# Nine slots of each layer's gather fetched row by row from SyncE's queue instead of by GpSimd

## The diff under test

In every layer nine fixed slots, one in every fifth bin from bin 7 on (slots 116, 196, 278, 360, 440, 522, 604, 686 and 766), are left out of POOL's gathers. SP fetches each of them with 128 plain DMAs, one for each row, into one of two side buffers outside the ring (`row_home`, taken in turn). The address of each row is loaded into SP's registers from a list of offsets, in values, that DVE makes once from the sorted list (`list_row_slots`) and rescales for layers 2 and 3 (`scale_row_slots`). The 128 rows go in four chunks of 32; the stores of the layer stand between the chunks where `STORED_AT` puts them. A DMA reads two values more than a row in layers 0 and 1, one more in layer 2. PE, and DVE in layer 3, wait for the side buffer (`rows_in`) before they use such a slot. The seven semaphores of `norm_steps` go; `link` does their work.

```diff
+ROW_BINS = [range(7, T - 1, 5)] * 4
+ROW_CHUNK = 32
+ROW_AHEAD = 12
+ROW_PACE = 10
+STORED_AT = (92, 170, 0, 170)
+ROW_READS = (WS + 2, WS + 2, D + 1, HW)
+def row_slot(b):
+    return b * BIN + 2 * (b // CB + 1)
...
+            def row_chunk(layer, at, part):
+                s, q, width, reads = ROW_SLOTS[layer][at], at % 2, ROW_WIDTHS[layer], ROW_READS[layer]
+                if part == 0 and at < 2:
+                    sp.wait_ge(sem["table_in"], TABLE_IN[layer])
+                    sp.wait_ge(sem["row_known"], layer + 1)
...
+                if part == 0 and at >= 2:
+                    sp.wait_ge(sem["summed"], row_slot_summed(layer, ROW_SLOTS[layer][at - 2]))
+                _, found = nc.values_load_multi_w_load_instructions(
+                    row_ids[layer % 2 if layer < 2 else 0][s % CH:s % CH + 1, part * ROW_CHUNK:(part + 1) * ROW_CHUNK],
...
+                for i, first in enumerate(found):
+                    e = part * ROW_CHUNK + i
+                    row = flat[bass.ds(first, reads)].rearrange("(a d) -> a d", a=1)
+                    sp.dma_start(home[e:e + 1, :], row).then_inc(rows_in[layer][q], 16)
+            def rows_among(layer, store):
+                j = 0
+                for at, s in enumerate(ROW_SLOTS[layer]):
+                    for part in range(ROW_PARTS):
+                        begins = s - ROW_AHEAD - (ROW_PARTS - part) * ROW_PACE
+                        while store is not None and j < NJ and STORED_AT[layer] + j * R <= begins:
+                            store(j)
+                            j += 1
+                        row_chunk(layer, at, part)
...
+                        pool.wait_ge(sem["row_known"], layer + 1)
...
+                    if s in ROW_SLOTS[layer]:
+                        continue
                     pool.indirect_dma_start(
...
+                    parts = ring_slot(layer, r, k, j)
+                    if g * G + j in ROW_SLOTS[layer]:
+                        pe.wait_ge(*rows_landed(layer, g * G + j))
+                        parts = row_operand(layer, ROW_SLOTS[layer].index(g * G + j) % 2)
+                    add_parts(slot_sum(j), chosen, parts).then_inc(sem["summed"], 1)
...
+            def list_row_slots(n):
+                chosen = cols[0:CH, 0:UC]
+                if n == 0:
+                    link(v.tensor_scalar(chosen, iota[0:CH, 1:UC + 1], cols[0:CH, 39:40], None, ALU.is_equal))
+                mine = row_sum[n][0:CH, :]
+                for c in range(UC):
+                    names = unit_rows[n][0:CH, c, :, 0]
+                    link(v.tensor_scalar(mine, names, chosen[:, 0:1], None, ALU.mult) if c == 0 else
+                         v.scalar_tensor_tensor(mine, names, chosen[:, c:c + 1], mine, ALU.mult, ALU.add))
+                v.tensor_scalar(row_ids[n][0:CH, :], mine, float(N_NODES - 1), float(WS), ALU.min,
+                                ALU.mult).then_inc(sem["row_known"], 1)
...
-                step(b, ins)
+                link(ins)
```

More of the change, by code:

```diff
@@ L98 @@
 assert NJ == SITERS
+ROW_BINS = [range(7, T - 1, 5)] * 4
+ROW_CHUNK = 32
+ROW_PARTS = P // ROW_CHUNK
+ROW_AHEAD = 12
+ROW_PACE = 10
+STORED_AT = (92, 170, 0, 170)
+ROW_WIDTHS = (WS, WS, D, HW)
+ROW_READS = (WS + 2, WS + 2, D + 1, HW)
+def row_slot(b):
+    return b * BIN + 2 * (b // CB + 1)
+ROW_SLOTS = [[row_slot(b) for b in bins] for bins in ROW_BINS]
+assert UC == BIN // 2 - 1 and all(s % BIN and s < SLOTS for slots in ROW_SLOTS for s in slots)
 RING_TILE = T - R3
@@ L230, in bin_ended, with gathers_in, gathers_until @@
     return [b for b in range(T) if last_work(b * BIN + BIN - 1) // G == g]
-def ring_uses(layer, n):
-    return sum(len(range(n, GROUPS, RINGS[i])) for i in range(layer) if n < RINGS[i])
+def gathers_in(layer, g):
+    return sum(s not in ROW_SLOTS[layer] for s in range(g * G, g * G + G))
+def gathers_until(layer, g):
+    n = g % RINGS[layer]
+    before = sum(gathers_in(i, h) for i in range(layer) if n < RINGS[i] for h in range(n, GROUPS, RINGS[i]))
+    return before + sum(gathers_in(layer, h) for h in range(n, g + 1, RINGS[layer]))
 def ring_place(layer, g):
@@ L441, in gnn_program, with row_home, row_operand @@
         meta = [meta_src, meta_dst, meta_src, meta_src]
+        row_sum = [ewW[:, n * P:(n + 1) * P] for n in range(2)]
+        row_ids = [rows.bitcast(I32) for rows in row_sum]
+        def row_home(layer, q):
+            if layer < 2:
+                return wide_parts[:, q * SLOTS3:q * SLOTS3 + WS + 2]
+            if layer == 2:
+                return ZT[:, q * HW:q * HW + D + 1]
+            return (ZT[:, 2 * G * P:2 * G * P + HW], W[:, 0:2, :].rearrange("p k d -> p (k d)")[:, 0:HW])[q]
+        def row_operand(layer, q):
+            return [row_home(layer, q)[:, i * D:(i + 1) * D] for i in range(2 if layer < 2 else 1)]
+        assert 2 * G * P + HW <= T * HW - R3 * HW and 2 * HW <= T * HW - R * HW
         LW = 1 + G
@@ L546, in gnn_program @@
         scattered2 = [ctx.enter_context(nc.semaphore(f"scattered2_{i}")) for i in range(SG)]
+        rows_in = [[ctx.enter_context(nc.semaphore(f"rows_in{i}_{q}")) for q in range(2)] for i in range(4)]
         attr_in = [ctx.enter_context(nc.semaphore(f"attr_in{i}")) for i in range(AR)]
@@ L580, in ring_filled_3 @@
             n = h % RG3
-            return gathered[n], 16 * G * (ring_uses(3, n) + h // RG3 + 1)
+            return gathered[n], 16 * gathers_until(3, h)
         def tiles(view, b, nt):
@@ new lines, in rows_among @@
+            def rows_among(layer, store):
[7 more added lines that the diff above has]
+                        row_chunk(layer, at, part)
+                if store is not None:
+                    for j in range(j, NJ):
+                        store(j)
@@ L1875, in bin_lanes @@
                 link(v.tensor_copy(cols[:, 34:35], whole))
+                link(v.tensor_scalar(whole, whole, 1, None, ALU.arith_shift_right))
+                link(v.tensor_copy(cols[:, 39:40], whole))
                 link(v.tensor_scalar(cols[:, 35:36], cols[:, 34:35], 0.0, None, ALU.is_equal))
@@ L2056, in _ @@
             take_list(0)
+            list_row_slots(0)
             def select(layer, r, k):
@@ L2139, in pass_on, with row_stats @@
                 dve.sem_inc(sem["stats_may"], 1)
-            def row_stats(n, step, b, s, rows):
+            def row_stats(n, b, s, rows):
                 pass_on()
@@ L2173, in rows_0 @@
                     ins = v.tensor_tensor(place(acc3, j, i), place(acc3, j, i), x, ALU.add)
-                step0(j, ins)
-                row_stats(0, step0, j, job_norms(0), [place(acc3, j, i) for i in range(len(rows))])
+                link(ins)
+                row_stats(0, j, job_norms(0), [place(acc3, j, i) for i in range(len(rows))])
             def scales_0(j):
-                one_over(0, step0b, j, job_norms(0), in_job(j), j + ROWS[0])
+                one_over(0, j, job_norms(0), in_job(j), j + ROWS[0])
             def parts_0(j):
@@ L2467, in rows_3 @@
                 rows = pair(Xf, j)
-                step3(j, v.scalar_tensor_tensor(rows, rows, SLOPE, rows, ALU.mult, ALU.max))
-                step3(j, v.tensor_tensor(rows, rows, pair(ACC, j), ALU.add))
-                row_stats(4, step3, j, job_norms(4), [place(X, j, i) for i in range(in_job(j))])
+                link(v.scalar_tensor_tensor(rows, rows, SLOPE, rows, ALU.mult, ALU.max))
+                link(v.tensor_tensor(rows, rows, pair(ACC, j), ALU.add))
+                row_stats(4, j, job_norms(4), [place(X, j, i) for i in range(in_job(j))])
             def scales_3(j):
-                one_over(4, step3b, j, job_norms(4), in_job(j), j + ROWS[3])
-            weight_step = norm_steps("job_w", 2)
+                one_over(4, j, job_norms(4), in_job(j), j + ROWS[3])
             def attend_round(i):
```

96 lines of the change are left out of this document (58 added, 38 removed).

## What the kernel has to compute

```python
edge_index = stack([src, dst])
x = ln(x + segment_sum((x @ W0.T + b)[dst], src))          # layer 0
agg = segment_sum(x[src], dst); z = relu(((1+eps)*x+agg) @ W1 + b1) @ W2 + b2
x = ln(x + relu(ln(z + x) * gamma + beta))                 # layer 1
agg = segment_sum(w_edge * x[dst], src)
x = ln(x + bn_relu(bn_relu(((1+eps)*x+agg) @ W1 + b1) @ W2 + b2))   # layer 2
h = lrelu(x @ w_W + w_b)                                   # layer 3: attention over the edges of src
alpha = segment_softmax([h[src], h[dst], lrelu(attr @ ew_W + ew_b)] @ a_W + a_b)
x = ln(x + lrelu(segment_sum(alpha * h[dst], src)))
```

## The kernel as it stood

| | us |
|---|---|
| three runs | 5307.81, 5319.09, 5320.76 (median 5319.09) |
| profiled execution, device time | 5308.59 |
| its span from first to last instruction | 5306.7 |
| POOL busy in the span | 3806.2 (72%) |
| DVE busy | 3589.8 (68%) |
| PE busy | 3050.4 (57%) |
| layers' gathers, first to last start | 1058.9 to 2041.5, 2067.0 to 3051.6, 3090.0 to 4072.1, 4251.8 to 5251.8 |

### Its profile

The page is one execution under the profiler, slowest core; times in us unless marked ns, Lnnn a source line. Parts: engine busy times, 40 slices in busy tenths (PEclk is TensorE's granted clock), DMA queues, the critical chain, the costliest instruction groups (busy, mean ns, idle before and its releaser), DMA issues.

```text
span 5306.7 us, 59918 instructions
## 1 busy us (share of the span) xinstructions
PE 3050.4 (57%) x13382; PEld 2432.0 (46%) x13382; DVE 3589.8 (68%) x11838; ACT 1581.5 (30%) x4870; POOL 3806.2 (72%) x3977
## 2 busy tenths in 40 slices
PE   5777776233333343545555546556666757777775
PEld 4555554133333333444444434444444545555554
DVE  9998998355555555666666645555554678888887
ACT  4222222000000000000000022222222657787876
POOL 7777777777777776777777757777775077777774
PEclk9998998556655665676676678887877978888988
DMA  4222222077777776777777723333332133434332
GB/s 117 74 79 78 77 76 71 20 214 221 225 221 221 225 222 192 213 216 215 216 215 214 217 88 104 105 105 105 105 106 80 44 102 106 112 110 112 110 112 74
DMA packets 304984, 732.53 MB, mean 138 GB/s; under 512 B 87490, under 2 KB 115353, under 8 KB 304648
## 3 DMA queue, kind: packets, MB, share of 16 engines
q0 software_dynamic: 226816, 621.38, 40.7%
q1 hardware_dynamic: 77832, 107.50, 6.5%
HBM read 681.22 MB, written 47.38 MB: 137 GB/s over the span
## 4 chain that ended last, share of the span: by engine, by line
PE 27%; DVE 22%; DMA 18%; POOL 17%; issue 11%; ACT 4%; DVEq 1%; SPq 0%; ACTq 0%; POOLq 0%
PE ps L1466 20%; POOL ZT_parts L894 10%; DMA ZT_parts<-table,meta_src 6%; DMA ZT_parts<-table,meta_dst 6%; DMA ZT<-table,meta_src 5%; DVE meta_src L2010 4%; POOL ZT L894 4%; DVE X L2433 3%; PE ps L1494 3%; DVE z L2373 2%; DVE meta_src L2013 2%; POOL rec_src L839 2%; DVE ps L1985 2%; DVE ZT L1987 2%; PE ps L1429 2%
## 5 line engine op out<-in xcount | busy, mean ns | idle before, releaser
L894 POOL DMA_INDIRECT ZT<-table,meta_src x1568 | 1506.9, 961 | 665.3 <-issue 321.7
L2103 DVE TENSOR_TENSOR ACC<-ps,ACC 128x256 f32 x2352 | 997.5, 424 | 773.0 <-PE ps L1466 502.7
L1466 PE MATMUL ps<-ZT_parts,xT_parts 128*128 128x256 f32 x3136 | 702.0, 411 | 519.9 <-DMA ZT_parts<-table,meta_src 274.1
L839 POOL DMA_INDIRECT rec_src<-ZT x784 | 758.3, 967 | 254.3 <-issue 233.8
L894 POOL DMA_INDIRECT ZT_parts<-table,meta_dst x784 | 747.0, 953 | 253.1 <-issue 163.3
L1466 PEld LDWEIGHTS ps<-ZT_parts,xT_parts 128*128 128x128 f32 x3136 | 669.0, 321 | 549.2 <-DMA ZT_parts<-table,meta_src 287.4
L894 POOL DMA_INDIRECT ZT_parts<-table,meta_src x784 | 745.1, 950 | 238.9 <-issue 161.2
L1466 PE MATMUL ps<-ZT,xT 128*128 128x256 f32 x1568 | 501.8, 490 | 142.1 <-DMA ZT<-table,meta_src 142.1
L1494 PE MATMUL ps<-ZT,xT 128*128 128x256 f32 x1664 | 498.8, 446 | 142.0 <-DVE X L2433 127.3
L1466 PEld LDWEIGHTS ps<-ZT,xT 128*128 128x128 f32 x1568 | 399.4, 258 | 247.9 <-DMA ZT<-table,meta_src 161.7
L1429 PE MATMUL ps<-ewW,xT 128*128 128x256 f32 x1568 | 486.1, 412 | 0.0
(11 more groups left out here) (439 smaller groups left out, 5229.8 us busy)
## 6 DMA issues: line engine op xcount, KB each, us to landing
ACC<-in_edge_attr SPq DMA_DIRECT2D x108, 256.0 KB
ZT<-table,meta_src POOLq DMA_INDIRECT x1568
ACC<-in_edge_attr SPq DMA_DIRECT2D x88, 224.0 KB
rec_src<-ZT POOLq DMA_INDIRECT x784
ZT_parts<-table,meta_src POOLq DMA_INDIRECT x784
ZT_parts<-table,meta_dst POOLq DMA_INDIRECT x784
table<-meta_dst SPq DMA_DIRECT2D x24, 512.0 KB
table<-meta_dst SPq DMA_DIRECT2D x47, 256.0 KB
```

Of the source, the lines that this page charges most:

```text
L839: pool.indirect_dma_start(rec_src, bass.IndirectOffsetOnAxis(ap=rec_of[0][:, c:c + 1], axis=0), pay_src[:, c, :], None).then_inc(scattered ...
L894: pool.indirect_dma_start(slot(s), None, rows, bass.IndirectOffsetOnAxis(ap=ids[:, s, 0:1].bitcast(I32), axis=0)).then_inc(gathered[s // G ...
L1466: mm = nc.tensor.matmul(o, chosen, part, start=(i == 0), stop=(i == len(parts) - 1))
L2103: v.tensor_tensor(dst, slot_sum(j), dst, ALU.add).then_inc(sem["added"], 1)
```

## Expected

POOL's own gather issue was taken to bound all layers; nine gathers fewer in each save 45.4 us, additions cost nothing, so 5308.6 - 45.4 = 5263.2, forecast as a median of 5267 us, range 5252 to 5303.

## Timing with the edit

Run time went down by 0.68%.

| | us |
|---|---|
| after, median of 4 runs | 5281.03 (5280.00 to 5285.47) |
| before, median of 4 runs (the three of the table of before among them) | 5319.74 (5307.81 to 5320.76) |
| ratio | 0.9932, 95% interval 0.9920 to 0.9945 |
| after, profiled execution | 5281.77, span 5279.8 |

The forecast was 5267 us, with a range of 5252 to 5303.

The account below looks back on a forecast made before the run.

Parts of the forecast that it names:

- What bounds the kernel: All four gather stretches: POOL waits for its own issue, 784 times a layer, 1.254 to 1.277 us a step.
- All of it lies on the path: Nine gathers fewer in each layer: the whole 45.4 us shortens the kernel, since a fixed tail follows each last gather.
- the third rival: Layer 3: DVE is the true bound, so its 11.5 us stay; 5278 us, chance 0.04.
- The ring's 10 us of slack: Start of layer 3: slot 0's place is gathered again 10 us after its sum, covering DVE's one step of 0.34 us.
- SP: SP's queue: 4608 row DMAs at 0.42 us, some 58 us a slot, cost nothing if rows arrive in time.
- The first and the second rival: SP slows POOL's gathers: 5355 us (0.08), partial some 5300 (0.07); rows come too slowly: some 6300 us (0.03).
- the second's milder form: Some slots only: a chunk late by more than the slack gives back 30 us or more, 5295 to 5305; chance 0.03.
- DMA engines: Same bytes on another queue, 0.11 us a row; even if the first engine fills up, the ring's 13.6 us covers it.
- DVE's additions: Offset steps at the start of layers 0 and 1, 3.1 us for nine, covered by 5.8 us: cost nothing.
- The sum: Whole kernel: 5308.6 - 45.4 = 5263.2 us against the profiled execution.
- a third of the distance: Added to the sum for the new median: a third of the 10.5 us between before's profiled execution and median, giving 5267.

Follow-up runs that it names:

- the lighter DVE: Changed kernel, but from group 3 of layer 3 DVE makes six of a group's eight masks: 5264.78 us; also without layer 3's row slots: 5273.39 us.
- The run with rows beside all gathers: Changed kernel, but POOL gathers all 784 slots too and the sums read the ring: 5313.30 us, ratio 1.0004 to before.
- the every-third-bin kernel: Changed kernel with row slots in every third bin of layers 0 to 2 (14, 14, 15), none in layer 3: 5287.71 us, ratio 0.9958 to before.

## Looking back

### Why the prediction was right, and where it was wrong

**What bounds the kernel.** Right for layers 0 to 2: POOL's issue sets the pace, and each gather left out is one step of 1.255 us. On the chip of the experiments the sum for three layers is 11.3 x 3 = 33.9 us, and the changed kernel measured 5310.52 - 5277.01 = 33.5 us.

**"All of it lies on the path".** This step failed, for layer 3, with its reason that "a layer ends a fixed tail after its last gather": the tail there grew from 54.9 to 64.0 us, and 11.5 of the 45.4 us stayed where they were. The range was wide enough to hold that, and the measured time lies in it although a quarter of the saving was counted wrongly. The text called it the third rival, gave it 5278 us and a chance of 0.04, with "DVE's 825 of 1000 us speak against it". The busy time was read as if the other 175 us were to be had. They are not: DVE waits for PE's transposed lines (`att`) and for its sums, and PE for DVE's additions and for ACT, and such a closed loop has a pace of its own, work plus round trips, to which each finished tile adds its layer norm. PE's waits from 4300 to 5200 us in the changed kernel as run in the experiments, 93 groups:

```profile
PE ps L1591 <- DVE X L2551: 114.0, 90, 2.5
PE ps L1734 <- ACT ZT L1328: 113.6, 122, 2.8
```

The runs with a step more on DVE (0.53 us for each, more than its own 0.415), with a quarter of the gathers left out (9.52 us a group from group 24 on, with POOL's gathers out of the way) and with the lighter DVE (rows pay 8.6 us) show it from three sides. The ring's 10 us of slack at the start of layer 3 was cited as cover, but slack read at one group says nothing of the two paces; it would have had to be followed through the layer. Before the change its least value was 10.8 us in the first hundred slots and 5.7 to 7.5 from slot 200 on; in the changed kernel's first profile it falls to 0.3 at the end.

The row that could have warned is in the waits of before: DVE at `ev`, the first step that needs a gather, waited only 17.9 us of 900 for it (with the lighter DVE, when POOL is the bound, it waits 43.0 and 44.9).

```profile
DVE ev L2366 <- DMA ZT<-table,meta_src: 17.9, 11, 2.5
DVE X L2433 <- issue: 32.2, 71, 0.8
```

A consumer that seldom waits for the engine that is said to bound it is itself near the bound.

**SP.** Taken at 0.42 us a row between 0.30 and 0.5, measured 0.39 to 0.42; 58 us a slot, measured 58 to 60, since the loads of 32 addresses cost 2.2 us instead of 1 on the mean. The first and the second rival (SP slows POOL, rows too slow) did not come; the every-third-bin kernel showed that the second's milder form, late chunks, stands close by, at a spacing of 48 slots instead of 80 and with little lead.

**DMA engines.** The run with rows beside all gathers moved 36 slots' rows more than before and cost nothing measurable, with a DMA share of 0.75 in layer 0 against 0.74. SP's queue moved 87048 packets in the changed kernel and 77832 before, two for each row DMA, one with the row's data and one of 4 bytes: a row went over one engine and kept it for 0.11 us in the mean in layers 0 and 1, as estimated. The rule of the Trainium skill that the prediction weighed ("DMA: Bandwidth & Descriptors", on why a DMA increments its semaphore by 16) is that such a row goes to few engines and that these are the lowest-numbered. The trace agrees with the first part, one packet of data a row; the second is neither shown nor refuted, since no view here parts the engines. The backlog that it could have brought did not reach the gathers.

**DVE's additions.** Right: at the start of layer 1 PE's first sum waited for the gather, and not for DVE, and comes 12.5 us after the first gather, as before (12.7).

```profile
2071.87 0.80 PE L1554 MATMUL ps<-ZT_parts,sel_x_parts 128*128 128x256 f32 x2 [23.58 <-DMA ZT_parts<-table,meta_dst]
```

**The sum.** With layer 3's 11.5 us left out the sum is 5274.7 against the profiled execution and 5285 against the median of before, and the measured 5281.03 lies between. The choice of a third of the distance, 3.5 of 10.5 us, was a guess, and worth 7 us.

**Left open.** Before's first three runs lie at 5307.8, 5319.1 and 5320.8 us, 11 to 13 us apart. The first profile of the changed kernel has 949 ns a gather and all eleven later profiles, one of the same kernel among them, 946. 3 ns for each of 3900 indirect DMAs would be a step of 12 us. Whether the steps of before are the same thing is not shown: no profile of a slower run of before was taken, and the kernel with rows in layer 3 alone, whose eleven runs lie between 5302.3 and 5317.2 us, has 946 ns in its profile of 5316.91 us. All eleven later profiles are from one chip, and whether the first was is not on record, so the 3 ns may belong to the chip.

### What to carry to other kernels

Where a ring lies between a producer and its consumers, don't read the bound off busy shares: follow the distance between them from the start of the stretch to the end. If it grows or is already near steady while the consumer hardly ever waits for data, the consumer's loop (its work plus its round trips) is as slow as the producer, and what is saved at the producer comes back in the tail. Ask it stretch by stretch: work that comes with every second group can make a loop slow whose other groups are fast. An idle queue such as SP's is a good place for work that a busy engine does one piece at a time, until its pieces fill the spacing between their due times and its lead is used up; whatever it must wait for at the start, such as a store placed too early, comes off that lead. And the price of one piece, also of the register steps around it, can be bounded well from unlike rows.

### What the runs showed of the hardware

- A one-row DMA with its address in a register costs SP 0.225 to 0.241 us of issue and 0.39 to 0.42 us from start to start, with 33 ns for the register addition and 29 ns for a move before it. A load of 32 addresses from SBUF to registers costs 2.2 us at the median, 3.5 at most in the first profile.
- Each of these DMAs made two packets, one of them with the whole row of 2056 or 1028 bytes.
- 4608 such DMAs beside 3136 indirect ones left the gathers' median at 946 ns.
- The gather's step is the same 1.255 us in layer 0 and in layer 2, for 128 rows of 2 KB and of 1 KB (layer 3's 257-value rows: 1.277 us), so here it doesn't follow the bytes.
- DVE's 128x128 masks took 300 ns in the mean beside POOL's unbroken gathers and 290 ns beside POOL waiting for a full ring; in the latter profile 298 ns for those beside a running gather and 281 for the others.
- The gathers of the same program took 949 ns at the median in one profiled execution and 946 in another, perhaps on another chip.
- A DVE step of 0.415 us, added to 101 groups, made the kernel 53 us longer, 0.53 us each.
